# An eight-core pre-norm transformer block: the drain after the last chunk written out as straight code

### Which function is being tuned?

```python
x = x + attn(layernorm(x))          # qkv, sparse causal "fenwick" mask, softmax, projection
x = x + ffn(layernorm(x))

def ffn(x):                          # M = 64, INNER = 16
    s = einsum('btd,dm->btm', x, Win) + bin
    h = relu(s[..., None] * W1 + b1)         # 64 x 16 values of each row
    g = einsum('btmh,mh->btm', h, W2) + b2
    return einsum('btm,md->btd', g, Wout) + bout
```

### What was edited?

The main loop now ends with the last chunk, and what came in the two extra steps is written out behind it.

- The FFN of the last chunk goes tile by tile: W_in, Relu, W2, W_out of its first tile, then of its last tile.
- The transposes of the last tile (of obuf ahead of the projection and of xn2 ahead of W_in) are eight TensorE transposes each, into the two PSUM banks of the scores; ScalarE copies one bank out, VectorE the other.
- The last tile's Relu: parts 0 to 3 on ScalarE, 4 to 7 on VectorE, each part in two instructions.
- The last tile is stored in two halves, each after its own residual add.

In the diff the guards that only follow from the shorter loop are left out.

```diff
-    for n in range(NIDX + 2):
+    for n in range(NIDX):
...
+    z = NIDX - 1
+    jobs += [("WO", z - 1, j) for j in range(4)]
+    jobs += [("WI", z, 0), ("PJ", z, 2), ("PJ", z, 3), ("W2", z, 0), ("WO", z, 0), ("WO", z, 1)]
+    jobs += [("WI", z, 1), ("W2", z, 1), ("WO", z, 2), ("WO", z, 3)]
...
+        m_ltr, m_lta, m_ltd, m_hd = sem("last_tr"), sem("last_act"), sem("last_dve"), sem("hidden_dve")
...
@@ SyncE @@
+            z = NIDX - 1
+            x2_t(z, 0)
+            store_y(z - 1, 0)
+            store_y(z - 1, 1)
+            store_y(z, 0)
+            for g in range(2):
+                sp.wait_ge(m_r2, 4 * z + 3 + g)
+                sp.dma_start(dram(d_y, z, 1)[:, g * 512:g * 512 + 512],
+                             x_half(TPC * z + 1, g)).then_inc(m_dy[z % XR][1], 16)
...
             for k in range(XR):
                 for i in range(TPC):
-                    sp.wait_ge(m_dy[k][i], 16 * (NIDX // XR))
+                    last = 16 if (k, i) == (z % XR, 1) else 0
+                    sp.wait_ge(m_dy[k][i], 16 * (NIDX // XR) + last)
...
@@ VectorE @@
+            def last_copy(k, dst):
+                dve.wait_ge(m_ltr, 2 * k + 2)
+                dve.tensor_copy(dst, psc[1][:, :].bitcast(BF16)[:, 0:512].rearrange("p (d q) -> p d q", d=4)).then_inc(m_ltd)
+            z, t = NIDX - 1, NTL - 1
+            ln2_norm(t - 1)
+            resid2(z - 1, 0)
+            resid2(z - 1, 1)
+            o_norm(t)
+            dve.wait_ge(m_pj, 2 * t)
+            last_copy(0, view(oT, 512, (128, 4), (1, 128)))
+            resid2(z - 1, 2)
+            resid2(z - 1, 3)
+            resid1(t, 0)
+            resid1(t, 1)
+            ln2_norm(t)
+            resid2(z, 0)
+            last_copy(1, view(xT2, 4 * CH + 128, (CH, 4), (1, 128)))
+            resid2(z, 1)
+            dve.wait_ge(m_wie, z + 2)
+            for ic in range(4, 8):
+                dve.tensor_scalar(hid[:, ic * CH + 128:ic * CH + 256], sdup[:, 128:256], col[:, W1 + ic:W1 + ic + 1],
+                                  col[:, B1 + ic:B1 + ic + 1], OP.mult, OP.add).then_inc(m_hd)
+            for ic in range(4, 8):
+                h = hid[:, ic * CH + 128:ic * CH + 256]
+                dve.wait_ge(m_hd, ic - 3)
+                dve.tensor_scalar(h, h, 0.0, None, OP.max).then_inc(m_hd)
+            resid2(z, 2)
+            resid2(z, 3)
...
@@ ScalarE @@
+            def last_copy(k, dst):
+                act.wait_ge(m_ltr, 2 * k + 1)
+                act.activation(dst, psc[0][:, :].bitcast(BF16)[:, 0:512].rearrange("p (d q) -> p d q", d=4),
+                               AF.Copy).then_inc(m_lta)
+            def s_tile(c, i):
+                act.wait_ge(m_wi, c + i + 1)
+                act.activation(sdup[:, i * 128:(i + 1) * 128], bank_of("WI", c, i)[:, 0:128], AF.Identity,
+                               bias=col[:, BIN:BIN + 1], scale=1.0).then_inc(m_wie)
+            def hidden_tile(c, i, n):
+                act.wait_ge(m_wie, c + i + 1)
+                for ic in range(n):
+                    act.activation(hid[:, ic * CH + i * 128:ic * CH + (i + 1) * 128], sdup[:, i * 128:(i + 1) * 128],
+                                   AF.Relu, bias=col[:, B1 + ic:B1 + ic + 1],
+                                   scale=col[:, W1 + ic:W1 + ic + 1]).then_inc(m_h)
+            def g_tile(c, i):
+                act.wait_ge(m_w2, c + i + 1)
+                act.activation(gaug[0:64, i * 128:(i + 1) * 128], bank_of("W2", c, i)[0:64, 0:128], AF.Identity,
+                               bias=col[0:64, B2:B2 + 1], scale=1.0).then_inc(m_w2e)
+            z, t = NIDX - 1, NTL - 1
+            s_tile(z, 0)
+            act.wait_ge(m_pj, 2 * t)
+            last_copy(0, view(oT, 0, (128, 4), (1, 128)))
+            act.wait_ge(m_w2, z)
+            hidden_tile(z, 0, 8)
+            act.wait_ge(m_wo, 4 * z)
+            g_tile(z, 0)
+            ln2_rstd(t)
+            last_copy(1, view(xT2, 128, (CH, 4), (1, 128)))
+            s_tile(z, 1)
+            hidden_tile(z, 1, 4)
+            g_tile(z, 1)
...
@@ TensorE @@
+            def last_transposes(k, src, o):
+                for h in range(2):
+                    for d in range(4):
+                        t = pe.transpose(psc[h][:, :].bitcast(BF16)[:, d * 128:(d + 1) * 128],
+                                         src[:, o + (4 * h + d) * 128:o + (4 * h + d + 1) * 128], ident[:, :])
+                    t.then_inc(m_ltr)
+            def w_in_tile(c, i):
+                b = take("WI", c, i)
+                for d in range(NDC):
+                    m = pe.matmul(b[:, 0:128], win[:, d * 128:(d + 1) * 128],
+                                  xT2[:, d * CH + i * 128:d * CH + (i + 1) * 128], start=(d == 0),
+                                  stop=(d == NDC - 1))
+                m.then_inc(m_wi)
+            def w_2_part(b, i, ic):
+                h0 = ic * CH + i * 128
+                return pe.matmul(b[:, 0:128], w2exp[:, ic * 128:(ic + 1) * 128], hid[:, h0:h0 + 128],
+                                 start=(ic == 0), stop=(ic == 7))
+            def w_out_half(c, j):
+                i, g = j // 2, j % 2
+                b = take("WO", c, j)
+                pe.matmul(b[:, :], gaug[:, i * 128:(i + 1) * 128], wout[:, g * 512:(g + 1) * 512], start=True,
+                          stop=True).then_inc(m_wo)
+            z, t = NIDX - 1, NTL - 1
+            pv(8 * NTL - 2)
+            w_out(z - 1, 0)
+            w_out(z - 1, 1)
+            pv(8 * NTL - 1)
+            far_add(t)
+            w_out(z - 1, 2)
+            w_out(z - 1, 3)
+            pe.wait_ge(m_x2t[0], 16 * (z + 1))
+            w_in_tile(z, 0)
+            pe.wait_ge(m_exp, 8 * NTL)
+            pe.wait_ge(m_on, t + 1)
+            last_transposes(0, obuf, 0)
+            for g in range(2):
+                b = take("PJ", z, 2 + g)
+                for d in range(NDC):
+                    if g == 0 and d == 0:
+                        pe.wait_ge(m_lta, 1)
+                    if g == 0 and d == 4:
+                        pe.wait_ge(m_ltd, 1)
+                    m = pe.matmul(b[:, :], oT[:, d * 128:(d + 1) * 128],
+                                  wproj[:, d * C + g * 512:d * C + (g + 1) * 512], start=(d == 0),
+                                  stop=(d == NDC - 1))
+                m.then_inc(m_pj)
+            b = take("W2", z, 0)
+            for ic in range(8):
+                pe.wait_ge(m_h, 8 * z + ic + 1)
+                m = w_2_part(b, 0, ic)
+            m.then_inc(m_w2)
+            pe.wait_ge(m_w2e, z + 1)
+            w_out_half(z, 0)
+            w_out_half(z, 1)
+            pe.wait_ge(m_n2, t + 1)
+            last_transposes(1, xn2, C)
+            pe.wait_ge(m_lta, 2)
+            pe.wait_ge(m_ltd, 2)
+            w_in_tile(z, 1)
+            b = take("W2", z, 1)
+            for ic in range(8):
+                if ic < 4:
+                    pe.wait_ge(m_h, 8 * (z + 1) + ic + 1)
+                else:
+                    pe.wait_ge(m_hd, ic + 1)
+                m = w_2_part(b, 1, ic)
+            m.then_inc(m_w2)
+            pe.wait_ge(m_w2e, z + 2)
+            w_out_half(z, 2)
+            w_out_half(z, 3)
```

More of the change, by code:

```diff
@@ L276, in o_t @@
                 sp.dma_start_transpose(view(oT, 0, (128, NDC), (1, 128)), obuf[:, 0:C]).then_inc(m_ott, 16)
-            for n in range(NIDX + 2):
-                steps, ahead = n < NIDX, n + 2 < NIDX
-                prev, prev2 = 0 <= n - 1 < NIDX, 0 <= n - 2 < NIDX
+            for n in range(NIDX):
+                ahead, prev, prev2 = n + 2 < NIDX, n >= 1, n >= 2
                 if prev:
@@ L294, in _ @@
                     x2_t(n - 1, 1)
-                if steps:
-                    o_t(TPC * n)
+                o_t(TPC * n)
                 if ahead:
@@ L484, in _ @@
             dve.wait_ge(m_mk, 16)
-            for n in range(NIDX + 2):
-                steps, nxt, ahead = n < NIDX, n + 1 < NIDX, n + 2 < NIDX
-                prev, prev2 = 0 <= n - 1 < NIDX, 0 <= n - 2 < NIDX
+            for n in range(NIDX):
+                nxt, ahead = n + 1 < NIDX, n + 2 < NIDX
+                prev, prev2 = n >= 1, n >= 2
                 for s in range(16):
@@ L491, in _ @@
                         o_norm(TPC * n - 1)
-                    if s == 10 and steps:
+                    if s == 10:
                         o_norm(TPC * n)
-                    if steps:
-                        mask_p(16 * n + s)
+                    mask_p(16 * n + s)
                     if s == 0:
-                        if steps and n:
+                        if n:
                             pad_q(TPC * n + 1)
@@ L527, in _ @@
                         ln1_norm(n + 2, s - 12)
-                    if s in (13, 14) and steps:
+                    if s in (13, 14):
                         resid1(TPC * n, s - 13)
+            def last_copy(k, dst):
[26 more added lines that the diff above has]
+            resid2(z, 3)
         @block.scalar
@@ L641, in _ @@
                     v_copy(c, j)
```

(28 more changed lines are left out.)

### Where does the old version spend its time?

The page is one execution under the profiler, slowest core; times in us unless marked ns, Lnnn a source line. Parts: engine busy times, 40 slices in busy tenths (PEclk is TensorE's granted clock), DMA queues, the critical chain, the costliest instruction groups (busy, mean ns, idle before and its releaser), DMA issues.

```text
span 736.7 us, 17627 instructions; the slowest of 8 cores (726.1 to 736.7 us)
## 1 busy us (share of the span) xinstructions
PE 648.7 (88%) x5628; PEld 447.4 (61%) x5628; DVE 509.3 (69%) x858; ACT 375.8 (51%) x865; POOL 340.2 (46%) x477
## 2 busy tenths in 40 slices
PE   1699679999999999999999999999999999996753
PEld 0584356676757676666757575767676675763421
DVE  4401667776778978888776677677788888776551
ACT  1344235656564655656564656455465656462512
POOL 3000291624255786757580404244265759666500
PEclk9999699999999999999999999999999999996775
DMA  9999341342534242333524343524343352414122
GB/s 180 163 164 166 89 59 30 69 120 44 145 58 144 44 130 60 89 113 45 142 47 144 59 144 59 137 51 114 74 79 110 45 144 58 88 30 87 30 85 71
DMA packets 112471, 68.33 MB, mean 93 GB/s; under 512 B 99775, under 2 KB 99903, under 8 KB 112384
## 3 DMA queue, kind: packets, MB, share of 16 engines
q1 hardware_dynamic: 106656, 58.24, 33.9%
q0 software_dynamic: 5728, 8.98, 8.3%
HBM read 35.29 MB, written 16.78 MB: 71 GB/s over the span
## 4 chain that ended last, share of the span: by engine, by line
PE 53%; DVE 24%; issue 11%; ACT 7%; DMA 3%; DVEq 1%; ACTq 0%; SPq 0%
PE p_job L719 19%; PE p_job L810 11%; PE p_job L735 8%; PE p_sc L750 4%; DVE s_obuf L424 4%; DVE s_bs L368 3%; PE p_o L770 3%; ACT s_pm L591 3%; DVE s_x L433 3%; DVE s_pm L414 2%; DVE s_ebuf L406 2%; DVE s_qZ L393 2%; DVE s_bs L436 2%; DMA s_oT<-s_obuf 2%; PE p_job L828 2%
## 5 line engine op out<-in xcount | busy, mean ns | idle before, releaser
L341 POOL TENSOR_TENSOR s_tmp<-s_vaug,s_sct 128x264 bf16<-128x264 bf16 x272 | 176.7, 683 | 199.8 <-PE p_o L801 199.8
L719 PE MATMUL p_job<-s_xT,s_wqkv 128*128 128x256 bf16 x2048 | 244.0, 274 | 6.8 <-ACT s_qT L564 4.7
L414 DVE TENSOR_TENSOR s_pm<-s_pm,s_mask 128x512 bf16<-128x512 bf16 (+1 forms) x256 | 144.8, 566 | 121.7 <-ACT s_pm L591 119.3
L719 PEld LDWEIGHTS p_job<-s_xT,s_wqkv 128*128 128x128 bf16 x2048 | 195.3, 98 | 34.2 <-issue 11.1
L591 ACT ACTIVATE s_pm<-p_sc 128x512 bf16<-128x512 f32 (+1 forms) x256 | 148.2, 581 | 74.7 <-PE p_o L770 50.8
L328 POOL TENSOR_TENSOR s_x<-s_x,s_bpb 128x256 f32<-128x256 f32 x128 | 102.5, 835 | 157.5 <-DVE s_bpb L518 79.5
L810 PE MATMUL p_job<-s_wproj,s_oT 128*128 128x512 bf16 x512 | 126.0, 391 | 6.3 <-DMA s_oT<-s_obuf 6.3
L735 PE MATMUL p_job<-s_wqkv,s_xT 128*128 128x512 bf16 x512 | 119.7, 379 | 0.0
L770 PE MATMUL p_o<-s_vaug,s_pm 128*128 128x66 bf16 x992 | 73.3, 195 | 33.1 <-DVE s_obuf L424 27.4
L750 PE MATMUL p_sc<-s_qZ,s_kT 128*128 128x256 bf16 x496 | 98.3, 279 | 1.9 <-ACT s_pm L591 1.9
L770 PEld LDWEIGHTS p_o<-s_vaug,s_pm 128*128 128x128 bf16 x992 | 63.0, 99 | 53.9 <-issue 46.4
(11 more groups left out here) (59 smaller groups left out, 486.3 us busy)
## 6 DMA issues: line engine op xcount, KB each, us to landing
s_x<-x SPq DMA_DIRECT2D x32, 512.0 KB, 4.5
y<-s_x SPq DMA_DIRECT2D x32, 512.0 KB, 2.9
s_wqkv<-wqkv POOLq DMA_DIRECT2D x3, 2048.0 KB, 35.4
s_wproj<-wproj POOLq DMA_DIRECT2D x1, 2048.0 KB, 62.9
s_xT<-s_xn SPq DMA_TRANSPOSE x60, 3.1
s_bpb<-bproj SPq DMA_DIRECT2D x1, 512.0 KB, 9.9
s_oT<-s_obuf SPq DMA_TRANSPOSE x32, 3.1
s_win<-win POOLq DMA_DIRECT2D x1, 256.0 KB, 63.2
```

Source lines behind the costliest of these rows:

```text
L341: pool.tensor_mul(tmp[:, j * VA_W + w0:j * VA_W + w0 + 4 * SLOT], vaug[:, v0 + w0:v0 + w0 + 4 * SLOT], view(sct, (t % TPC) * 48 + j * 16 + ...
L414: dve.tensor_tensor(pm[:, p0:p0 + w], pm[:, p0:p0 + w], mask[:, 0:w], OP.min).then_inc(m_mask)
L719: t = pe.matmul(b[:, k * CH:(k + 1) * CH], wqkv[:, w:w + 128], xT[:, x0:x0 + CH], start=(k == 0 and d == 0), stop=(k == 1 and d == NDC - 1))
```

### How fast was the old version?

| | |
|---|---|
| time, median of 3 runs | 734.1 us (733.41 to 734.64) |
| the profiled execution's own time | 738.23 us |
| its span on the slowest core (core 1) | 736.7 us; all cores 726.1 to 736.7 |
| mean granted TensorE clock of the cores | 0.957 (core 1) to 0.970 |
| granted clock, core 1, 700 to 705, 705 to 710, 710 to 715 us | 0.85, 0.50, 0.62 |
| granted clock, 715 to 720, 720 to 725, 725 to 730, 730 to 736.7 us | 1.00, 0.56, 0.50, 0.50 |
| TensorE, VectorE, ScalarE busy | 88%, 69%, 51% of the span |
| ScalarE, 128 x 512 read from PSUM (L591) | 581 ns each |
| VectorE, 128 x 512 from PSUM added in SBUF (L452) | 681 ns each |

### Did it help?

Run time went down by 1.1%.

With the change the kernel takes 727.4 us (median of 8 runs, 723.79 to 730.64). Against the kernel before, timed on the same chip, the ratio is 0.9891, with a 95% interval of 0.9855 to 0.9927: of 734.1 us that is 8.0 us less (5.4 to 10.6). The ratio is that of the means, 727.4 us against 735.4 us for six executions of the kernel before on that chip; two more, at 796 and 818 us in a slower state, are left out. From the 734.1 us of the first three the median is 6.7 us lower. The executions still differ among themselves by several microseconds, so a stage of one or two is read from the traces, core by core.

What follows compares the result with a forecast made beforehand. The prediction took one serial chain after the last tile's attention output (706.9 us) to bound the end; savings on its transposes, W_in, S copy, Relu/W2, G, output adds and store sum to 6.2 us, giving 727.9 us, range 725.8 to 730.4.

Steps and rivals of the forecast that it cites:

- Up to 706.9 us the change keeps the order on all engines: Before the last tile's attention output is written, at 706.9 us, the order of work on all engines stays unchanged.
- First transpose: Last obuf ahead of the projection: TensorE transposes (1 us) and copies (0.6 us each) start the projection at 710.0 instead of 710.2.
- The projection keeps its 5.4 us; some of its half-rate part may go: Projection of the last tile: still 5.4 us, though busier TensorE ahead of it may remove some half-rate time.
- Second transpose: Last xn2 ahead of W_in: TensorE transposes, copy and hops end near 721.0 instead of 722.5 by DMA, 1.4 us saved.
- W_in: FFN input matmuls of the last tile: on 128 columns 1.9 us becomes 1.0, 0.9 us saved.
- the copy of W_in's output, Relu and W2: Last tile's FFN middle: S copy saves 0.1 us; Relu shared by ScalarE and VectorE saves 2.1 with W2's tail.
- the copy of W2's output, W_out and the adds: Last tile's FFN end: G saves 0.1 us; two adds instead of four after the last matmuls save 1.1.
- store: Final output store: half a tile instead of a whole one saves 0.3 of some 3.1 us.
- The strongest way to the other side: TensorE clock in the body: a slowest core 0.01 lower would take some 8 us more, ending at about 736 us.

### Why was the prediction right?

The main cause of the gain: behind the last write of the attention output the kernel is one serial chain on every core, and the change shortened its links. From that write to the end of the span the eight cores took 29.7 us before and 22.4 us after (medians), 7.3 us less. The whole kernel became 6.7 us shorter from median to median (734.1 to 727.4) and 8.0 us (5.4 to 10.6) by the ratio to executions on the same chip, so this stretch accounts for the gain within the scatter. No single part bears the gain. With only the split of the FFN by tile kept (both transposes by DMA, Relu on ScalarE alone, the last tile stored whole) the stretch took 26.5 us, so the split brings 3.3 of the 7.3. Taken back one by one in the full change, the TensorE transpose of xn2 is worth 1.9 us, the Relu shared with VectorE 0.9, and the TensorE transpose of obuf 0.5 in its wait. The half store, compared between the split alone and the full change, is worth 0.5 (3.01 against 2.55 us from the last add to the end). These parts add up to about 7.0 of the 7.3 us. They are shown for this stretch, in one execution of each kernel; the whole times are too scattered to show them.

Point by point against the forecast of 6.2 us saved and 727.9 us (measured 727.4, 6.7 less than 734.1). That the two times agree within 0.5 us is in part luck: the stretch gave 1.1 us more than forecast, and executions of the changed kernel lie up to 7 us apart. The mechanism, a chain whose links each get shorter, was right.

- "Up to 706.9 us the change keeps the order on all engines" (up to the last write of obuf): borne out as far as the traces go. The earliest core ended that write at 696.7 us before and at 697.2 after. The latest one came 5.9 us earlier (706.9 to 701.0), which is a difference among cores within one execution; whether the change has any part in it stays open. With it the two profiled spans differ by 14.5 us, twice what the stretch behind the write explains.
- First transpose (of obuf, ahead of the projection), forecast to save 0.2: 0.48. The forecast put the eight transposes at half clock, 1 us; they took 0.61, with a granted clock of 1.00 on all eight cores. At half clock they took 1.06 us, on six cores of the other kernels, so the estimate was right for that level and the level was wrong. The step that limits was named rightly: the projection's first bank is released by a residual add that VectorE does behind its copy. With that add ahead of the copy the projection started 2.1 instead of 2.85 us after the write.
- "The projection keeps its 5.4 us; some of its half-rate part may go": five cores kept it (5.27 to 5.30 us), and on three it ran at full clock in 3.61 us. As a sure term it was zero; it was worth 1.7 us on those three cores, the largest thing that the sum left out.
- Second transpose (of xn2, ahead of W_in), forecast 1.4: 1.8 (3.38 to 1.59 us), again because the transposes took 0.61 us on five cores and 0.76 to 0.80 on three instead of 1, and VectorE's copy 0.42 instead of about 0.6.
- W_in 0.9 forecast, 0.86 measured; the copy of W_in's output, Relu and W2 2.2 forecast, 2.02 measured; the copy of W2's output, W_out and the adds 1.2 forecast, 1.25 measured; store 0.3 forecast, 0.58 measured. The mis-sized terms are the two transposes, the store and the projection, all on the side of a larger gain.
- The strongest way to the other side, a lower TensorE clock in the body of the slowest core: it did not come. The mean granted clock was 0.974 to 0.976 in the profiled execution after, against 0.957 to 0.970 before. In the seven other executions after, the slowest core had 0.965 to 0.975 and took 723.2 to 729.1 us, so the body's clock may still move the time as far as the whole change does.

The Trainium skill, "VectorE: DVE Perf Modes", section "The three transpose paths", gives 390 ns for a TensorE transpose of 128 x 128 bf16 and 1309 ns for one by the DMA crossbar. The Trainium skill, same page, section "Rules for kernel authors", advises TensorE for a 128 x 128 transpose where a PSUM destination will do. The traces here agree on the order for a group of eight: 1.59 us through TensorE and two copies, 3.38 us by DMA, from the end of the normalisation to the start of W_in. They also show that neither figure multiplies by eight: as an estimate from that page, eight times would be 3.1 and 10.5 us.

### What carries over to other kernels?

Where a pipeline runs out, busy shares say little; follow the serial chain behind the last full stage and price it link by link, since each link (a transfer, a half-used engine, a whole-tile store) is time at the end. Splitting the last piece so that only its last part is on the chain gained 3.3 us here, nearly as much as the other parts together (4.0). When a step is moved to another engine, look at what else that step's successor waits for: here a buffer released by an add queued behind a copy cost 0.7 us that one line in another place gave back. In that execution six of eight cores instead of three also ran the projection wholly at full clock, 1.7 us shorter than the others after the change. What it is worth for the whole time was not shown.

### What did the runs show of the hardware?

Whether the projection behind the last attention tile ran wholly at full clock went with TensorE's wait in front of it (up to the first matmul), but the wait alone did not decide it. With the transpose by DMA (the kernel before, the split alone, and obuf alone taken back to DMA) none of 24 cores had a projection wholly at full clock; TensorE had waited 4.4 to 4.8 us in the kernel before, 1.9 to 2.8 us in the two others. With the transposes on TensorE the wait was one and the same on every core, 1.38 us, and it was 5 of 24 (the changed kernel and the two that took back xn2's transpose or the shared Relu). With the add moved ahead of the copy it was 6 of 8: the six had waited 0.65 us. The two others had waited only 0.41 us, but on them the clock had fallen before the wait began (granted clock 0.50 and 0.56 from the write of obuf to the projection). So the level ahead of the wait counts too. Of the cores that still had full clock when the wait began, none of 13 kept it through the projection in the first group, 5 of 20 in the second, and 6 of 6 in the last. Where it was lost after 1.38 us, on 15 cores, it fell only when the projection was under way again, 0.0 to 0.5 us after its first weight load. Cores 7 and 5 after the change show both outcomes at this wait. The two rows of core 7 are its projection and the stretch 700 to 705 us (the last three columns are granted clock, DMA share, GB/s):

```profile
703.82 3.61 PE L1056 MATMUL p_job<-s_wproj,s_oT 128*128 128x512 bf16 x16 [1.38 <-DVE s_x L466]
```

```profile
700.00:705.00 5.00, 2.23 (x22) 1.52 (x23) 2.58 (x4) 2.91 (x8) 0.00 (x0) 1.00 0.36 123
```

On core 5 the projection took 5.30 us after the same wait, and its stretch from 700 to 705 us reads:

```profile
700.00:705.00 5.00, 3.62 (x12) 1.36 (x11) 1.81 (x4) 3.68 (x10) 0.00 (x0) 0.69 0.26 105
```

The granted clock was at its upper level (2.4 GHz) throughout on core 7 and fell to the lower one (1.2 GHz) for part of the stretch on core 5. What decides between the two at this wait was not tried and stays open.

Halving an instruction does not halve its time on ScalarE: eight Relu of 256 columns took 4.04 us before, eight of 128 columns 3.19, so nearly four fifths of the time stayed.
